# Attention and mixture of experts on one core: the key projections of batches 2 and 3 placed one turn earlier

## The chip, the cores and the metric

The kernel runs on one core of a Trainium2 chip. The metric is the device time of one execution in microseconds (us). Each program is executed several times and the median counts.

## The reference

```python
xn = _layernorm(x, axis=-1)                 # x: (4, 512, 128)
s = _L0_attn_ref(xn, ...)                   # 16 heads of 8, causal
g = _silu(_L0_ffn_ref(xn, gate_w, w1, w2))  # 16 experts, top 1, capacity 160
x = x + s * g
# inside the attention:
qk = x @ qk_w + qk_b
q, k = jnp.split(qk, 2, axis=-1)
v = x @ v_w
scores = einsum('bhqd,bhkd->bhqk', q, k) / sqrt(hd)      # then the causal mask
attn = softmax(scores, axis=-1)
new_attn = resid_gain * attn + skip_gain * eye - centre_gain * uniform
out = einsum('bhqk,bhkd->bhqd', new_attn, v) ... @ cproj_w
# inside the experts (tokens gathered by expert):
h = relu(einsum('ecd,edh->ech', dispatch, w1))           # 128 -> 512
expert_out = einsum('ech,ehd->ecd', h, w2)               # 512 -> 128
```

## The kernel before

The program is written by hand, engine by engine, and every engine walks through the same list of work. The list is made before any instruction is issued: `place(kind, arg, stage, turn)` (L79) enters a piece of work at a stage and a turn, and `stage_order(k)` (L162) writes out stage k as five turns (0 to 4). There are 16 stages that count, one for each group of four heads (four groups for each of the four batches), and some at either end.

A turn holds two kinds of attention scores, and behind them the pieces that were placed in it, in the order of the `place` calls:

- scores by query (kind `s1`, TensorE L811, with a mask by a second matmul, L883). They run eight turns ahead and serve only to find row maxima. VectorE takes the maxima (L1154 for one head, L1158 for two heads together), and three PSUM banks, `s1_bank`, go round.
- scores by key (kind `s2`, TensorE L911, `s2_bank`, two banks). ScalarE turns them into exponentials (`probs`, L731), GpSimd masks these (L627), and TensorE weighs the values with them (L955).
- placed pieces. All that lie in this text's path go through two PSUM banks, `mi_bank`, which are dealt out in turn: the uses are numbered in the order of the list (`uses`, L178), a use takes the bank of its number's parity, and `take` (L352) makes TensorE wait until the use two places before has been emptied.

The pieces of concern are these:

- the projection of the queries and of the keys of a batch, `("qk", (b, 0))` and `("qk", (b, 1))`: one float32 matmul of 512 columns on TensorE (L796). ScalarE then writes the bfloat16 part of it (`split_hi`, L684), VectorE the rest (`split_rest`, L1134) and gives the bank free. One stage later ScalarE writes the middle parts (L689), GpSimd the lowest (`split_lo`, L443), and SyncE places them by DMA in `stack` (L488), where batch b is first read in the scores by query, at turn 2 of stage 6 for batch 2 and of stage 10 for batch 3.
- an expert's first layer, `("hid", (e, 0))` and `("hid", (e, 1))`: four matmuls each in the profile (L1001), in a `mi_bank` each, emptied by ScalarE (L753).
- an expert's second layer, `("res", e)`: eight matmuls (L1011), emptied by VectorE (L1356). When it is done, SyncE loads the weights of expert e + 3 (L494, L495).
- row maxima to `stack`: VectorE splits them (L1264 to L1270), TensorE turns them (L985), ScalarE copies (L762), SyncE places them (L503).

In stage 3 (and stage 7) the query projection of batch 2 (3) is at turn 2, the second layer of expert 2 (8) at turn 3, and the key projection and then the first layer of expert 3 (9) at turn 4. The lines that set this:

```python
        at = (b - 1) * NG - 1
        place("qk", (b, 0), at, 2)
        place("qk", (b, 1), at, 4)
        ...
    ffn = [(1, 4)] + [(stage, turn) for stage in range(2, K) for turn in (1, 3, 4)]
        ...
        place("hid", (e, 0), *ffn[2 * e])
        place("hid", (e, 1), *ffn[2 * e])
        place("res", e, *ffn[2 * e + 1])
```

Of the kernel before, what the change touches and what calls it, by code (L numbers as in the profile page):

```python
# [21 lines left out]
def attention_moe_block(nc, x, qk_w, qk_b, v_w, cproj_w, resid_gain, skip_gain, centre_gain, gate_w, w1, w2, out):  # L22
# [56 lines left out]
    def place(kind, arg, stage, turn):  # L79
        tasks.setdefault(stage * ROUNDS + turn, []).append((kind, arg))  # L80
# [27 lines left out]
    for b in range(2, B):  # L108
        place("fill", b, 2 * b - 3, 3)
        at = (b - 1) * NG - 1  # L110
        place("qk", (b, 0), at, 2)
        place("qk", (b, 1), at, 4)
        place("qk_mid", b, at + 1, 0)
        place("qk_low", b, at + 1, 0)
        place("place", (b, 0), at + 1, 1)
        place("place", (b, 1), at + 1, 1)
# [1284 lines left out]
```

## Time and profile before

| | |
|---|---|
| median of 3 runs | 232.41 us (232.4 to 232.55) |
| the profiled execution's own time | 232.33 us |
| its span, first to last instruction | 230.6 us |
| mean granted TensorE clock | 0.977 |
| idle time of TensorE before L1001, put down to L1134 | 2.2 us, 2 times |

The span leaves out 1.7 us around it, which the device time counts. Busy time is a sum over an engine's instructions, and the chain of waits follows back from the last instruction what released what. In the chain a matmul counts only for the time by which it moved the end, so its figures are shorter than the durations in the timeline, in which matmuls overlap.

### The profile page before, as it was taken

What the parts mean: (1) busy time and instruction counts of PE and PEld (TensorE: products, weight loads), DVE (VectorE), ACT (ScalarE), POOL (GpSimd) and SP (SyncE); (2) the same over time, 40 slices, a digit from 0 to 9 for tenths busy, and PEclk for the clock granted to TensorE, in tenths of its full rate; (3) what the DMA queues carried; (4) which work ended last, traced back from release to release, by engine and by line L of the source; (5) the groups of instructions that cost most, each with busy time, mean ns of one, the idle gap of its engine ahead of it and who ended that gap; (6) DMA issues with size and microseconds to landing.
All of it is one profiled execution on the core that took longest, in us unless ns stands there. A gap on an engine that the chain in (4) does not pass through costs nothing.

```text
span 230.6 us, 4956 instructions
## 1 busy us (share of the span) xinstructions
PE 203.9 (88%) x1776; PEld 118.0 (51%) x1778; DVE 183.3 (79%) x559; ACT 136.9 (59%) x269; POOL 100.2 (43%) x134
## 2 busy tenths in 40 slices
PE   5977578769999998999999989999999998888981
PEld 1445323333656553665665645646566653444561
DVE  5893969897956985989799859897898798985574
ACT  3474213555587666746767657567577764578850
POOL 8009557787411518431523134313431326777123
PEclk9999979976999999999999999999999999999999
DMA  5879401647503205783334055932410002221014
GB/s 168 261 197 253 143 23 58 179 107 216 110 3 92 92 4 138 159 209 92 96 94 135 6 141 119 244 98 63 122 51 0 5 2 60 58 49 49 23 38 144
DMA packets 28905, 23.65 MB, mean 103 GB/s; under 512 B 2657, under 2 KB 25778, under 8 KB 28850
## 3 DMA queue, kind: packets, MB, share of 16 engines
q1 hardware_dynamic: 27824, 21.26, 35.1%
q0 software_dynamic: 1024, 2.07, 3.2%
q8 instruction: 14, 0.23, 0.5%
q14 instruction: 9, 0.07, 0.1%
q10 hardware_dynamic: 34, 0.01, 0.0%
HBM read 13.40 MB, written 4.72 MB: 79 GB/s over the span
## 4 chain that ended last, share of the span: by engine, by line
PE 64%; DVE 21%; ACT 5%; DMA 3%; issue 3%; SPq 1%; POOL 1%; DVEq 0%; POOLq 0%; ACTq 0%
PE o_bank L955 14%; PE s_bank L911 10%; PE mi_bank L1001 7%; PE s_bank L811 6%; DVE s_bank L1154 5%; PE mi_bank L1011 5%; PE s_bank L883 4%; PE mi_bank L796 3%; DMA stack<-mx_rows 3%; PE s_bank L783 3%; PE mi_bank L991 2%; PE mi_bank L974 2%; PE mi_bank L985 2%; DVE rest L1134 2%; ACT parts L684 2%
## 5 line engine op out<-in xcount | busy, mean ns | idle before, releaser
L731 ACT ACTIVATE probs<-s_bank 128x512 f32<-128x512 f32 x160 | 86.5, 594 | 36.3 <-PE s_bank L911 23.7
L1154 DVE CUSTOM_DVE_ANT_0 s_bank<-s_bank,causal 128x512 f32<-128x512 f32 (+1 forms) x128 | 77.8, 644 | 16.0 <-PE s_bank L811 15.8
L627 POOL TENSOR_SCALAR_AFFINE_SELECT probs<-probs 128x512 f32<-128x512 f32 x44 | 27.4, 634 | 82.4 <-ACT probs L731 82.4
L811 PE MATMUL s_bank<-stack 64*128 64x512 bf16 (+3 forms) x256 | 56.0, 309 | 5.2 <-DVE mx L1154 4.2
L911 PE MATMUL s_bank<-stack 64*128 64x128 bf16 (+3 forms) x256 | 48.6, 305 | 3.4 <-DMA stack<-mx_rows 2.1
L955 PE MATMUL o_bank<-probs,v_row 128*18 128x256 f32 (+3 forms) x512 | 41.4, 442 | 0.0
L1158 DVE TENSOR_REDUCE mx<-s_bank 128x2 f32<-128x256 f32 (+1 forms) x64 | 32.7, 553 | 1.8 <-PE s_bank L883 1.8
L911 PEld LDWEIGHTS s_bank<-stack 64*128 64x128 bf16 x256 | 15.4, 94 | 29.4 <-ACT probs L731 16.6
L811 PEld LDWEIGHTS s_bank<-stack 64*128 64x128 bf16 x256 | 19.3, 95 | 16.6 <-DVE mx L1154 12.0
L1001 PE MATMUL mi_bank<-slot_xT,w_sb 128*128 128x160 f32 x128 | 21.1, 304 | 2.5 <-DVE rest L1134 2.2
L955 PEld LDWEIGHTS o_bank<-probs,v_row 128*18 128x18 f32 x512 | 11.9, 97 | 19.0 <-issue 13.2
L1011 PE MATMUL mi_bank<-hid,w_sb 128*128 128x160 f32 x128 | 20.2, 301 | 0.7 <-DVE att_T L1306 0.7
L1001 PEld LDWEIGHTS mi_bank<-slot_xT,w_sb 128*128 128x128 f32 x128 | 18.1, 190 | 5.0 <-DVE rest L1134 2.7
L586 POOL DMA_INDIRECT slot_rows<-xn,idx x16 | 15.8, 988 | 8.6 <-issue 4.6
L594 POOL DMA_INDIRECT xn<-result_rows,idx x16 | 16.9, 1054 | 5.7 <-issue 4.6
L1011 PEld LDWEIGHTS mi_bank<-hid,w_sb 128*128 128x128 f32 x128 | 17.9, 190 | 1.3 <-DVE att_T L1306 1.2
L762 ACT ACTIVATE mx_rows<-mi_bank 12x512 bf16<-12x512 bf16 x16 | 9.4, 585 | 15.1 <-PE mi_bank L985 15.1
L753 ACT ACTIVATE hid<-mi_bank 128x320 f32<-128x320 f32 x32 | 13.7, 442 | 7.7 <-PE mi_bank L1001 6.9
L1154 DVE DVE_READ_ACCUMULATOR2_ANT mx<- 128x1 f32 x128 | 18.1, 141 | 0.0
L783 PE MATMUL s_bank<-causal,identb 128*128 128x512 bf16 x35 | 11.8, 468 | 3.0 <-POOL identb L557 2.8
L684 ACT ACTIVATE parts<-mi_bank,bias 128x512 bf16<-128x512 f32 x8 | 5.5, 687 | 15.0 <-PE mi_bank L796 15.0
L883 PE MATMUL s_bank<-causal,identb 128*128 128x256 bf16 x64 | 13.1, 287 | 0.0
(139 smaller groups left out, 271.7 us busy)
## 6 DMA issues: line engine op xcount, KB each, us to landing
w_sb<-in_L_ffn_w SPq DMA_DIRECT2D x32, 256.0 KB, 3.1
stack<-parts SPq DMA_DIRECT2D x24, 256.0 KB, 4.4
slot_sb<-slot_rows SPq DMA_DIRECT2D x5, 256.0 KB, 4.0
result_rows<-slot_sb SPq DMA_DIRECT2D x5, 256.0 KB, 2.4
x_sb<-in_L_attn_x SPq DMA_DIRECT2D x4, 256.0 KB, 4.0
out<-w_sb SPq DMA_DIRECT2D x3, 256.0 KB, 2.3
stack<-mx_rows SPq DMA_DIRECT2D x32, 6.0 KB
slot_rows<-in_L_attn_x SPq DMA_DIRECT2D x1, 256.0 KB, 7.5
```

The lines of the kernel that those rows point to most:

```text
L594: pool.indirect_dma_start(fg[:, t, :], None, result_rows, bass.IndirectOffsetOnAxis(ap=idx[:, t:t + 1].bitcast(U32), axis=0), bounds_check ...
L627: nc.gpsimd.affine_select(out=v, in_=v, compare_op=ALU.is_ge, fill=0.0, base=0, pattern=[[0, G], [1, P]], channel_multiplier=-1).then_inc( ...
L731: nc.scalar.activation(probs[:, k % 2, S2_ITEMS[at], :], scores_bank(n)[:, :], ACT.Exp, scale=SCALE).then_inc(s2_free, 1)
L783: nc.tensor.matmul(unused[:, :], identb[:, :], causal[:, :], start=True, stop=True)
L811: mm = nc.tensor.matmul(pt[:, j * w:(j + 1) * w] if len(blocks) > 1 else pt[:, 0:w], stack[rows, b, g * GP + j, 0, qt * P:(qt + 1) * P], s ...
L883: nc.tensor.matmul(diag, identb[:, :], neg, start=False, stop=True, skip_group_check=True)\
L911: mm = nc.tensor.matmul(pt[:, at:at + w], stack[rows, b, g * GP + j, 1, kb * P:(kb + 1) * P], stack[rows, b, g * GP + j, 0, kb * P:S], sta ...
L955: mm = nc.tensor.matmul(o_bank[32 * j:32 * j + 2 * BLK, kb * P:S], v_row[:, b * QT + kb, first:first + 2 * BLK], probs_of(k % 2, j, kb), s ...
L1001: mm = nc.tensor.matmul(m[:, j * CAP:(j + 1) * CAP], w1_sb[:, e % WR, at:at + P], slot_xT[:, e * CAP:(e + 1) * CAP], start=True, stop=True ...
L1011: mm = nc.tensor.matmul(m[:, 0:CAP], w2_sb[:, e % WR, c, :], hid[:, c, :], start=(c == 0), stop=(c == FC - 1))
L1154: nc.vector.tensor_tensor_reduce(bank, bank, causal[:, S - w:S], 1.0, NEG, ALU.add, ALU.max, mx[:, k % 2, half, j, qt:qt + 1]).then_inc(s1 ...
L1158: nc.vector.tensor_reduce(mx[:, k % 2, half, :, qt], scores, AX.X, ALU.max).then_inc(s1_free, 1)
```

## The change

For batches 2 and 3 the key projection is placed at turn 3 of stages 3 and 7, and no longer at turn 4. Since it is placed ahead of the experts' pieces in the code, it stands ahead of the second layer in turn 3, as it stood ahead of the next expert's first layer in turn 4.

```diff
@@ -109,7 +109,7 @@
         place("fill", b, 2 * b - 3, 3)
         at = (b - 1) * NG - 1
         place("qk", (b, 0), at, 2)
-        place("qk", (b, 1), at, 4)
+        place("qk", (b, 1), at, 3)
         place("qk_mid", b, at + 1, 0)
         place("qk_low", b, at + 1, 0)
         place("place", (b, 0), at + 1, 1)
```

On TensorE, stage 3, from the masks of turn 3 on, before the change (a row is a group of equal matmuls as the program issues them; an expert's piece is profiled as twice as many):

```order
L883 MATMUL s1_bank0<-causal,identb 128x256
L883 MATMUL s1_bank1<-causal,identb 128x256
L1011 MATMUL mi_bank1<-hid,w2_sb 128x160 [waits mi_free0,mi_free1]
L1011 MATMUL mi_bank1<-hid,w2_sb 128x160 x3
L911 MATMUL s2_bank0<-stack 128x256 [waits s2_free]
L911 MATMUL s2_bank0<-stack 128x256
L811 MATMUL s1_bank2<-stack 128x512 [waits s1_free]
L911 MATMUL s2_bank1<-stack 128x256 [waits s2_free]
L911 MATMUL s2_bank1<-stack 128x256
L811 MATMUL s1_bank0<-stack 128x384 [waits s1_free]
L796 MATMUL mi_bank0<-attn,wqk 128x512 [waits mi_free1,mi_free0]
L1001 MATMUL mi_bank1<-slot_xT,w1_sb 128x160 [waits mi_free1,w_ring0]
```

The same place with the change:

```order
L883 MATMUL s1_bank0<-causal,identb 128x256
L883 MATMUL s1_bank1<-causal,identb 128x256
L796 MATMUL mi_bank1<-attn,wqk 128x512 [waits mi_free1]
L1011 MATMUL mi_bank0<-hid,w2_sb 128x160 [waits mi_free0,mi_free1]
L1011 MATMUL mi_bank0<-hid,w2_sb 128x160 x3
L911 MATMUL s2_bank0<-stack 128x256 [waits s2_free]
L911 MATMUL s2_bank0<-stack 128x256
L811 MATMUL s1_bank2<-stack 128x512 [waits s1_free]
L911 MATMUL s2_bank1<-stack 128x256 [waits s2_free]
L911 MATMUL s2_bank1<-stack 128x256
L811 MATMUL s1_bank0<-stack 128x384 [waits s1_free]
L1001 MATMUL mi_bank1<-slot_xT,w1_sb 128x160 [waits mi_free1,w_ring0]
```

The key projection moves ahead of the second layer and of turn 4's scores, and the two change banks. Before, the second half of the first layer (the two matmuls behind the last row, in `mi_bank0`) took the bank of the keys; with the change it is the first half (`mi_bank1`), and the second half takes the bank of the second layer. Stage 7 reads the same with the banks exchanged.

On VectorE at the same place, as a difference:

```order
 L1158 TENSOR_REDUCE mx<-s_bank 128x2 x2
-L1356 COPY slot_xT<-mi_bank 128x160
-L1154 ISA s_bank,mx<-s_bank,causal 128x512
-L1154 ISA mx 128x1
-L1154 ISA s_bank,mx<-s_bank,causal 128x384
-L1154 ISA mx 128x1
-L1134 SCALAR_TENSOR_TENSOR rest<-mi_bank,bias,parts 128x512
+L1134 SCALAR_TENSOR_TENSOR rest<-mi_bank,bias,parts 128x512
+L1356 COPY slot_xT<-mi_bank 128x160
+L1154 ISA s_bank,mx<-s_bank,causal 128x512
+L1154 ISA mx 128x1
+L1154 ISA s_bank,mx<-s_bank,causal 128x384
+L1154 ISA mx 128x1
```

The rest of the keys moves ahead of the second layer's copy and of the two row maxima of turn 4. On ScalarE, likewise, the bfloat16 part of the keys (L684) moves ahead of the two exponentials of turn 4. GpSimd's order and SyncE's are the same; only the bank that the load of the next weights waits on is another.

## Rows read from the trace of the kernel before

**Rows 1.** The profile page: busy time by engine, its share of the span

```profile
PE 203.9 (88%) x1776; PEld 118.0 (51%) x1778; DVE 183.3 (79%) x559; ACT 136.9 (59%) x269; POOL 100.2 (43%) x134
```

**Rows 2.** The profile page: the chain that ended last, by engine

```profile
PE 64%; DVE 21%; ACT 5%; DMA 3%; issue 3%; SPq 1%; POOL 1%; DVEq 0%; POOLq 0%; ACTq 0%
```

**Rows 3.** Waits of the whole run: us in total, times, longest

```profile
PEld mi_bank L1001 <- DVE rest L1134: 2.7, 2, 1.3
...
PE mi_bank L1001 <- DVE rest L1134: 2.2, 2, 1.1
```

**Rows 4.** The chain, stage 3, turns 3 and 4: start, us, what

```profile
84.83 0.33 PE s_bank L883 x2
85.16 1.09 PE mi_bank L1011 x8
...
86.79 1.07 PE mi_bank L796 x2
...
87.89 0.70 ACT parts L684
...
88.67 0.76 DVE rest L1134
...
89.48 0.81 PE mi_bank L1001 x4
```

**Rows 5.** Stretches: us, busy us of PE, PEld, DVE, ACT, POOL, clock, DMA

```profile
85.16:90.29 5.13, 4.04 (x26) 2.74 (x27) 3.13 (x10) 2.69 (x6) 4.47 (x4) 1.00 0.45 117
90.29:94.42 4.13, 4.13 (x40) 2.13 (x43) 3.37 (x9) 3.65 (x8) 2.86 (x4) 1.00 0.24 61
110.48:113.39 2.91, 2.91 (x24) 2.33 (x25) 2.38 (x9) 2.01 (x5) 1.53 (x3) 1.00 0.13 25
132.38:137.51 5.13, 4.04 (x26) 2.74 (x27) 3.12 (x10) 2.69 (x6) 1.86 (x3) 1.00 0.41 117
```

**Rows 6.** The chain, stage 5, the first layer in turn 4

```profile
112.11 1.28 PE mi_bank L1001 x8
```

**Rows 7.** Timeline, stage 3: start, us, engine, line, what; idle before and its releaser

```profile
83.44 0.75 DVE L1134 SCALAR_TENSOR_TENSOR rest<-mi_bank,bias,parts 128x512 f32<-128x512 f32 x1 [0.20 <-ACT parts L684]
...
84.22 0.59 ACT L762 ACTIVATE mx_rows<-mi_bank 12x512 bf16<-12x512 bf16 x1 [0.88 <-PE mi_bank L985]
...
84.71 1.05 ACT L731 ACTIVATE probs<-s_bank 128x512 f32<-128x512 f32 x2
...
85.19 0.75 DVE L1158 TENSOR_REDUCE mx<-s_bank 128x2 f32<-128x256 f32 x2
...
86.28 0.33 DVE L1356 COPY slot_xT<-mi_bank 128x160 f32<-128x160 f32 x1 [0.35 <-PE mi_bank L1011]
...
86.64 0.70 DVE L1154 CUSTOM_DVE_ANT_0 s_bank<-s_bank,causal 128x512 f32<-128x512 f32 x1
...
87.77 0.14 DVE L1154 DVE_READ_ACCUMULATOR2_ANT mx<- 128x1 f32 x1
...
90.68 0.57 DVE L1154 CUSTOM_DVE_ANT_0 s_bank<-s_bank,causal 128x384 f32<-128x384 f32 x1 [1.26 <-PE s_bank L811]
```

**Rows 8.** Timeline, GpSimd and VectorE at the end of stage 3 and in stage 4

```profile
90.49 0.63 POOL L627 TENSOR_SCALAR_AFFINE_SELECT probs<-probs 128x512 f32<-128x512 f32 x1
...
92.39 2.28 POOL L443 TENSOR_TENSOR parts<-rest,parts 128x512 bf16<-128x512 f32 x2 [1.27 <-ACT parts L689]
...
94.04 0.66 DVE L1264 CAST mx_parts<-mx 128x16 bf16<-128x16 f32 x1
...
95.32 0.17 DVE L1268 CAST mx_parts<-mx_rest 128x16 bf16<-128x16 f32 x1
```

**Rows 9.** Waits of SyncE's queue over the whole run: us in total, times, longest

```profile
SPq L488 <- ACT parts L689: 7.9, 3, 3.6
```

**Rows 10.** Timeline, SyncE's queue and TensorE's weight loads, stages 4 and 5

```profile
98.22 1.57 SPq L503 DMA_DIRECT2D stack<-mx_rows  x2
...
103.32 0.09 PEld L911 LDWEIGHTS s_bank<-stack 64*128 64x128 bf16 x1 [0.17 <-issue]
```

## The prediction

> **What bounds the kernel now.** I read the page first. TensorE is busy for 88% of the span and VectorE for 79% [rows 1], and the chain that ended last lies on TensorE for 64% and on VectorE for 21% [rows 2]. The granted clock is 1.00, the 2.4 GHz level, in every stretch used below [rows 5], so nothing here hangs on the clock. The kernel runs mostly at TensorE's pace, and a wait on TensorE in the middle of it moves the end.
>
> Then the list of waits. Two waits of TensorE at L1001, an expert's first layer, end with L1134, the rest of a projection: 2.2 us together, 1.1 us each, and 1.3 us before the weight load that goes ahead of the matmul [rows 3]. The chain shows one of them in stage 3 [rows 4]: the key projection ends on the chain at 86.79 + 1.07 = 87.86, ScalarE writes its first part (87.89, 0.70), VectorE the rest (88.67, 0.76), and at 89.48 TensorE goes on with the second half of the first layer. That half wants the PSUM bank in which the keys lie. The chain leaves TensorE there, so nothing else covers that time. Stage 7 has the other: its stretch from the second layer to the end of turn 4 lasts 5.13 us with 4.04 us of TensorE in it, as in stage 3 [rows 5].
>
> The third view sets the price. Stage 5 has the same turns 3 and 4 without a key projection, and takes 2.91 us from the second layer to the end of turn 4, with TensorE busy for all of it [rows 5]. So the key projection costs stages 3 and 7 5.13 - 2.91 = 2.22 us each. Of this 1.07 us is the matmul on the chain [rows 4], and 1.15 us is the wait that it causes.
>
> **The change, part by part.** No instruction is added or removed. On TensorE the projection goes ahead of the second layer. Its 1.07 us stays. What changes is the distance from the keys to the work that wants their bank: the second layer (1.09) and turn 4's scores (86.79 - 85.16 - 1.09 = 0.54), 1.63 us in all, now lie between the projection and the first layer [rows 4].
>
> I laid out stage 3 anew from the end of turn 3's masks, 84.83 + 0.33 = 85.16 [rows 4]. Keys to 86.23, second layer to 87.32, scores of turn 4 to 87.86. From the end of the projection to the work released by the rest it took 89.48 - 87.86 = 1.62 us [rows 4], so now the bank comes free for TensorE at 86.23 + 1.62 = 87.85. TensorE gets there at 87.86. That is a tie, with 0.01 us to spare. Behind the scores the whole first layer took 1.28 us on the chain of stage 5 [rows 6], hence 89.14, against 89.48 + 0.81 = 90.29 before: 1.15 us less. If TensorE has to wait after all and the first half takes 0.81 us as after the wait [rows 4], the end is 87.85 + 0.81 + half of 1.09 = 89.2, or 1.08 less. I take 1.1 us a stage, and the two stages together give **-2.2 us**.
>
> What the tie rests on, one by one:
>
> - *Bank of the keys.* They now take the query's bank, freed by the rest of the query at 83.44 + 0.75 = 84.19 [rows 7]. TensorE wants it at 85.16: 0.97 us to spare, no wait.
> - *Bank of the second layer.* It is now that of the turned maxima, which ScalarE empties by 84.22 + 0.59 = 84.81 [rows 7]. Wanted at 86.23: no wait.
> - *ScalarE.* The first part of the keys is now queued behind turn 3's exponentials, which end at 84.71 + 1.05 = 85.76 [rows 7], and ahead of turn 4's, which can't start before TensorE's scores behind 87.32. It runs from about 86.3 to 87.0 in a gap. Cost nothing. Without this gap the whole sum goes.
> - *VectorE.* It ends turn 3's maxima at 85.94 [rows 7], then stands at the rest until ScalarE is done, and takes it at about 87.05 to 87.80. Behind it in the queue are now the second layer's copy (0.33) and the two maxima of turn 4, from 86.64 to 87.91, 1.27 us [rows 7]. They end at 87.80 + 0.33 + 1.27 = 89.4 or so. The maxima of the next turn came 90.68 - 90.29 = 0.39 us behind TensorE's turn start, after 1.26 us of idle time [rows 7], so they are now possible at 89.14 + 0.39 = 89.53. VectorE is ready 0.1 us earlier. The first bank of turn 4 comes free at 88.13 + 0.70 = 88.8, and TensorE wants it for the second score of turn 0, after 89.14. The copy frees the second half's bank at 88.13, and that half comes at about 87.86 + 0.73 = 88.6. All three are near, and none holds TensorE.
> - *ScalarE behind turn 4* has the order of work that stage 5 has, and there the next turn follows without a wait [rows 5].
> - *GpSimd.* In stage 3 it fills the tile of batch 3 and then masks until 90.49 + 0.63 = 91.12 [rows 8], and this does not move with TensorE. Behind it stand the lowest parts of batch 2, which began at 92.39 [rows 8] and would now be wanted at 91.29. There are 0.17 us to spare.
> - *SyncE's queue.* The second layer ends 1.07 us later, so the weights of the expert three on are loaded 1.07 us later in time; they are wanted in stage 5 (9). The first DMA of the batch's parts, behind that load in the queue, slips with it, by less than the 3.6 us for which SyncE at the longest waits for the middle parts [rows 9]. The placing of row maxima in stage 4 was issued from 98.22 to 99.79 and its reader came at 103.32 [rows 10], 3.5 us later.
> - *The parts' reader* is in stage 6 (10); an earlier key part gains nothing there.
>
> Behind turn 4 everything follows from TensorE: the stretch after it has TensorE busy for all of its 4.13 us while VectorE works 3.37 [rows 5]. So I let the gain through to the end: 232.33 - 2.2 = 230.1 for the profiled execution, and 230.2 for the median, which is 0.08 us above it.
>
> **A rule weighed against a row.** The split of maxima in stage 4 shows a cast of 0.66 us that takes 0.17 us elsewhere, and it ends at 94.70, when GpSimd ends the lowest parts at 94.67 [rows 8]. So VectorE was held there until GpSimd was done. The Trainium skill, "SBUF — State Buffer", section "Who interferes with whom", states that the port pair the two engines share is an exclusive lock and the loser waits for the whole instruction. By that rule the rest of the keys (one input in PSUM) would be untouched by the fills beside which it now runs, and each 0.1 us by which the lowest parts start later against VectorE would add 0.1 us to the split. In stage 3 the rest took 0.76 us [rows 4] in a stretch in which GpSimd was busy for 4.47 us of 5.13 [rows 5], so the sum stays the same by row and by rule. What the rule adds is a rival.
>
> **The rivals.**
>
> *Half the gain.* The tie goes the wrong way by a half of a microsecond a stage: VectorE's queue is now rest, copy, maxima, and if ScalarE's part starts 0.3 us late, the first half, the second half and turn 0's score each find their bank a little late. In stage 3 GpSimd's lowest parts can add to it by holding the split (this is the lock named above). For it: three margins of 0.0 to 0.4 us. Against it: each delay is of the same cause, so they don't add up, and VectorE has 5.13 - 3.13 = 2.0 us idle in the stretch [rows 5]. With 0.55 us kept a stage: 232.4 - 1.1 = 231.3.
>
> *No gain.* VectorE, not TensorE, sets the pace from stage 4 on, and what TensorE wins is handed back as a wait for `s1_bank`. In the two stretches together VectorE works 3.13 + 3.37 = 6.5 us of 9.26 [rows 5]; with 1.1 us less it is 6.5 of 8.2. It would need 8.2. The time would be 232.4.
>
> *Slower.* The rest of the keys stands at the head of VectorE's queue and waits, and the maxima behind it free the banks of TensorE's scores. One mechanism, with its point: the first bank of turn 4 comes free at 88.8 and is wanted at about 89.3, so a first part that is late by 0.5 us begins to cost, and by 0.5 + 1.1 = 1.6 us it has eaten the gain. That is so if ScalarE writes it at 88.6 and not 87.0, for instance if turn 3's exponentials ended at 87.9 and not 85.76 [rows 7]. If it were 2 us late in both stages, each would lose 0.4 us: 233.2. Nothing in the rows makes ScalarE that late.
>
> That the change doesn't do what it says is excluded by the order: the keys do stand ahead of the second layer on all engines.
>
> **How the numbers follow.** A measurement of this kernel can tell about 0.2% or 0.46 us from no change. I give 0.78 to the forecast, 0.10 to half the gain, 0.07 to none and 0.05 to slower. So faster 0.88, same 0.07, slower 0.05. The likeliest time is 230.2 us. The forecast's own bounds are 1.15 us a stage and a little (the first weight load behind a wait took 0.2 us more, and both could vanish), 229.8, and 0.8 us a stage, 230.8. Taking in most of the case of half the gain, the range is 229.8 to 231.3.
>
> **What the profile should show.** The waits of L1001 for L1134 are gone or under 0.2 us. From the end of turn 3's masks to the end of turn 4 stages 3 and 7 last about 4.0 us and not 5.13. L1134 starts about 1.1 us behind the end of turn 3's maxima, and VectorE idles there instead of before stage 4. L684 lies between the exponentials of turns 3 and 4. Stage 4 is as long as before. I am wrong if TensorE has new waits for L1154 in turns 0 and 1 of stages 4 and 8, if L1001 still waits for over 0.5 us, if L443 starts late and the split of stage 4 is held for longer, or if the two stretches are shorter and the gain is given back further on.

## The result, and the profile after

Against the runs of the kernel before, the changed kernel's ratio is 0.9876, 95% interval 0.9843 to 0.991: 8 executions from 229.16 to 232.65 us, median 230.1. The interval lies wholly below 1: it is faster. Here and below an execution that took over 1.5% more than the fastest of its kernel, as the one of 232.65 us did, stays out of the ratios, and out of the ranges and lines through executions. Applied to 232.41 us the ratio gives 229.5 us, below the range that was given; the interval runs from 228.8 to 230.3 us and takes in the forecast of 230.2. The profiled execution took 229.88 us against 232.33 before, a ratio of 0.9895.

The page of the changed kernel, busy time by engine, and the first layer's group with its idle time:

```profile
PE 203.6 (89%) x1778; PEld 118.0 (52%) x1778; DVE 182.7 (80%) x559; ACT 137.2 (60%) x269; POOL 100.0 (44%) x134
...
L1001 PE MATMUL mi_bank<-slot_xT,w_sb 128*128 128x160 f32 x128 | 20.8, 304 | 0.5 <-ACT slot_xT L748 0.4
```

The wait for L1134 [rows 3] is no longer in the list of waits, and TensorE's idle time before L1001 is 0.5 us and has another releaser. The chain of the changed kernel at the place of [rows 4] (start, us, what):

```profile
84.85 0.33 PE s_bank L883 x2
85.18 0.86 PE mi_bank L796 x2
86.04 1.09 PE mi_bank L1011 x8
...
87.67 0.09 issue
87.76 1.32 PE mi_bank L1001 x8
89.09 0.48 PE s_bank L911 x2
```

From the end of the masks to the end of turn 4 it is 89.09 - 85.18 = 3.91 us, where it was 90.29 - 85.16 = 5.13 [rows 4, 5]: 1.22 us less. Stage 7 gives the same to 0.01 us. The two stretches after the change (columns as in [rows 5]):

```profile
85.18:89.09 3.91, 3.82 (x26) 2.72 (x27) 2.94 (x10) 2.80 (x6) 3.25 (x4) 1.00 0.24 43
131.15:135.06 3.91, 3.82 (x27) 2.72 (x27) 2.94 (x10) 2.81 (x6) 1.67 (x3) 1.00 0.21 49
```

The timeline of ScalarE, VectorE and GpSimd there, in the changed kernel:

```profile
86.08 0.69 ACT L684 ACTIVATE parts<-mi_bank,bias 128x512 bf16<-128x512 f32 x1 [0.30 <-PE mi_bank L796]
86.86 0.75 DVE L1134 SCALAR_TENSOR_TENSOR rest<-mi_bank,bias,parts 128x512 f32<-128x512 f32 x1 [0.91 <-ACT parts L684]
...
88.89 0.14 DVE L1154 DVE_READ_ACCUMULATOR2_ANT mx<- 128x1 f32 x1
...
89.48 0.57 DVE L1154 CUSTOM_DVE_ANT_0 s_bank<-s_bank,causal 128x384 f32<-128x384 f32 x1 [0.45 <-PE s_bank L811]
...
90.50 0.64 POOL L627 TENSOR_SCALAR_AFFINE_SELECT probs<-probs 128x512 f32<-128x512 f32 x1
...
91.19 2.27 POOL L443 TENSOR_TENSOR parts<-rest,parts 128x512 bf16<-128x512 f32 x2
```

The rest in the kernel before, with the idle time of VectorE ahead of it:

```profile
88.67 0.75 DVE L1134 SCALAR_TENSOR_TENSOR rest<-mi_bank,bias,parts 128x512 f32<-128x512 f32 x1 [0.76 <-ACT parts L684]
```

VectorE now idles 0.91 us before the rest and 0.45 us before the next turn's maximum, in place of 0.76 us and 1.26 us [rows 7]; it is ready before TensorE. GpSimd's last mask ends at 91.14 and the lowest parts begin at 91.19, which is 1.2 us earlier than before, as is all of stage 4: they are not held up.

To compare executions I cut each trace at two marks on the chain: the first layer of expert 2 (79.87 before, 79.88 after) and the second layer of expert 14 (183.95, 181.49), the last second layer that the chain lists. The three pieces before the change:

```profile
0.00:79.87 79.87, 65.47 (x456) 34.54 (x459) 62.43 (x209) 40.22 (x80) 42.31 (x58) 0.94 0.51 137
79.87:183.95 104.08, 100.69 (x918) 61.23 (x918) 87.06 (x262) 69.31 (x139) 34.74 (x54) 1.00 0.39 98
183.95:230.60 46.65, 37.74 (x406) 22.24 (x405) 33.80 (x90) 27.41 (x51) 23.11 (x23) 0.99 0.19 52
```

and after it:

```profile
0.00:79.88 79.88, 65.63 (x458) 34.52 (x459) 62.34 (x209) 40.21 (x80) 42.18 (x58) 0.94 0.51 137
79.88:181.49 101.61, 100.23 (x919) 61.23 (x918) 86.61 (x262) 69.53 (x139) 34.74 (x54) 1.00 0.39 101
181.49:228.10 46.61, 37.75 (x407) 22.25 (x405) 33.80 (x90) 27.43 (x51) 23.10 (x23) 0.98 0.20 52
```

The middle piece is 2.47 us shorter, the other two are the same to 0.04 us. From here on "the stretch" is this middle piece. It is the better measure: the granted clock is 1.00 in it, and two traces of one kernel agree in it within 0.02 us.

### The profile page after: what moved, and what is told of

It reads as the page before. It is cut to its first block, busy times and chain, and to the rows that moved or that the text cites. A ratio compares the mean times of both kernels' runs of the same rounds, so it can differ in the third digit from the quotient of the medians.

```text
span 228.1 us, 4958 instructions
## 1 busy us (share of the span) xinstructions
PE 203.6 (89%) x1778; PEld 118.0 (52%) x1778; DVE 182.7 (80%) x559; ACT 137.2 (60%) x269; POOL 100.0 (44%) x134
## 4 chain that ended last, share of the span: by engine, by line
PE 65%; DVE 21%; ACT 4%; DMA 3%; issue 3%; SPq 1%; POOL 1%; POOLq 0%; DVEq 0%; ACTq 0%
PE o_bank L955 15%; PE s_bank L911 10%; PE mi_bank L1001 8%; PE s_bank L811 7%; DVE s_bank L1154 5%; PE mi_bank L1011 5%; PE s_bank L883 4%; PE mi_bank L796 3%; DMA stack<-mx_rows 3%; PE s_bank L783 3%; PE mi_bank L991 2%; PE mi_bank L974 2%; PE mi_bank L985 2%; DVE attn L1296 1%; SPq L503 1%
## 5 line engine op out<-in xcount | busy, mean ns | idle before, releaser
L1001 PE MATMUL mi_bank<-slot_xT,w_sb 128*128 128x160 f32 x128 | 20.8, 304 | 0.5 <-ACT slot_xT L748 0.4
L1001 PEld LDWEIGHTS mi_bank<-slot_xT,w_sb 128*128 128x128 f32 x128 | 17.9, 190 | 2.0 <-issue 1.3
L684 ACT ACTIVATE parts<-mi_bank,bias 128x512 bf16<-128x512 f32 x8 | 5.5, 687 | 15.4 <-PE mi_bank L796 15.4
```

What stands on the lines that cost most here:

```text
L1001: mm = nc.tensor.matmul(m[:, j * CAP:(j + 1) * CAP], w1_sb[:, e % WR, at:at + P], slot_xT[:, e * CAP:(e + 1) * CAP], start=True, stop=True ...
```

## The experiments

### The two kernels once more: e1 and e2

e1 is the changed kernel, e2 the kernel before, with no edit.

> The changed kernel itself, timed once more. The two traces differ by 2.45 us (232.33 against 229.88, ratio 0.9895), all of it in the two stretches of stages 3 and 7. Theory A: that is the whole gain, and the ratio 0.9876 of the first timing is its lower side; then this one gives 0.987 to 0.992 and a profiled time of 229.7 to 230.1. Rival B: a part of the gain, about 0.4 us, lies outside the two stretches and shows only over many executions; then the ratio is again 0.988 or less, time 229.6 or less.

> The kernel before, timed against itself: what a ratio means here. Theory A: 0.998 to 1.002, with single executions spread by 1% or more, which is then the noise in which the 0.4 us lie. Rival B would need this spread to be under 0.2%.

e1: ratio 0.9903 (0.9871 to 0.9935), profiled 229.84 us. e2: 0.9987 (0.9951 to 1.0023). Single executions of the kernel before went from 230.73 to 234.13 us (31 of them). In the traces the stretch is 101.63 us for e1 and 104.07 us for e2: -2.45 and -0.01 against 104.08. So theory A holds, and the 0.4 us by which the first timing went further are within what a timing of this kernel tells. The spread has a visible partner. A straight line through time over mean granted clock has 0.9 us for 0.01 of clock (-92 us per unit over the 31 executions of before, whose clocks average 0.968). At a clock of 0.970 it gives 232.6 us for the kernel before. Such lines through the executions of the changed kernel give 230.2 us from the first timing and 230.25 us from e1. That is 2.3 to 2.4 us of gain at one clock.

### One batch at a time: e7 and e8

```diff
-        place("qk", (b, 1), at, 3)
+        place("qk", (b, 1), at, 3 if b == 2 else 4)   # e7; b == 3 in e8
```

> Only batch 2's keys moved (stage 3). Theory A: 1.22 us, 231.1 us, stage 3 as in the changed kernel and stage 7 as before. Rival F (GpSimd's fill in stage 3 takes a part back): under 1.0 us here.

> Only batch 3's keys moved (stage 7, where GpSimd has no fill). Theory A: 1.23 us, 231.1 us. Rival F: 1.4 us or more here and under 1.0 in the one with batch 2.

Both stretches are 102.86 us, -1.22 each. The gain is additive, and GpSimd's fill in stage 3 took nothing back; rival F is out. The timed ratios, 0.995 (0.9918 to 0.9981) and 0.9974 (0.9937 to 1.001), can't tell the two apart. Both profiled executions, 231.81 and 232.34 us, are longer than the sum says, and the piece behind the stretch tells why. In e8:

```profile
182.68:230.60 47.92, 39.19 (x406) 22.75 (x405) 33.73 (x90) 27.46 (x51) 23.09 (x23) 0.96 0.19 51
```

It took 47.92 us at a clock of 0.96 against 46.65 at 0.99 before. The clock was granted lower there in the traces of e3, e7 and e8, and in none of the other eleven, which include other placements of the same work; I have not found what it goes with.

### Where in turns 3 and 4 the keys stand: e5 and e4

e5 puts them in turn 3 behind the second layer, e4 in turn 4 behind the first layer.

```diff
-        place("qk", (b, 1), at, 3)
...
         place("hid", (e, 1), *ffn[2 * e])
+        if e in (3, 9):                                # e4
+            place("qk", (2 + e // 8, 1), *ffn[2 * e])
         place("res", e, *ffn[2 * e + 1])
+        if e in (2, 8):                                # e5
+            place("qk", (2 + e // 8, 1), *ffn[2 * e + 1])
```

> Keys in turn 3 as in the change, but behind the second layer. Theory A by its arithmetic: from the end of turn 3's masks 1.09 (second layer) + 0.86 (keys) + 0.54 (scores) + 0.73 (first half of the first layer) = 3.22 us; the keys' bank comes free 1.62 us behind the keys, at 3.57, then 0.81 for the second half: 4.38 against 5.13 us before, 0.75 us a stage, 230.8 us, with L1001 waiting for L1134 by 0.2 to 0.4 us each. Rival D (any place in turn 3 gives the whole gain, because what counts is to be out of turn 4): 229.9 us.

e5's stretch is 102.58 us, -1.50 or 0.75 a stage, which is theory A's figure. The chain of e5, and below it what waited for L1135 (the rest; the edit shifts lines by one):

```profile
87.54 0.87 PE mi_bank L797 x2
...
90.03 0.81 PE mi_bank L1002 x4
```

```profile
PEld mi_bank L1002: 1.2, 2
PE mi_bank L1002: 0.7, 2
```

The first half of the first layer lies ahead of the second row, so TensorE had work for 1.27 us behind the keys. The second half started 90.03 - 87.54 - 0.87 = 1.62 us behind the projection, as in the kernel before, and TensorE waited 0.35 us each time. Distance to the work that wants the bank decides, not the turn. Rival D is out. (Timed: 0.9941, 0.9902 to 0.9981.)

> Keys stay in turn 4 but stand behind the first layer of expert 3 (9), so nothing on TensorE wants their bank for a long time. If only TensorE's wait for the bank matters, this gains 1.36 us a stage, 229.6 us. Rival C: the keys' parts then stand on ScalarE ahead of turn 0's exponentials and on VectorE ahead of turn 0's maxima, both start about 1 us later, and TensorE waits for them in turns 0 and 1: 230.5 to 232.0 us, with new waits of L811 or L911.

e4's stretch is 103.08 us, -1.00 and not the -2.7 of TensorE's wait alone. The weight load of the keys there, and the chain of e4:

```profile
87.11 0.30 PEld L797 LDWEIGHTS mi_bank<-attn,wqk 128*128 128x128 f32 x2 [0.24 <-ACT hid L754]
```

```profile
87.11 1.14 PE mi_bank L797 x2
...
88.28 0.70 ACT parts L685
...
89.07 0.75 DVE rest L1135
89.82 0.47 DVE s_bank L1155
90.29 0.06 DVE mx L1155
90.35 0.46 DVE s_bank L1155
...
90.92 0.39 PE s_bank L812 x2
```

The keys cost 1.14 us here, since their own bank, that of the first layer's first half, is emptied by ScalarE only just before and their weight load waits for it. Behind them the chain leaves TensorE again, by the same ScalarE and VectorE pieces. This time nobody wants the keys' bank, but VectorE does the rest ahead of turn 0's maxima, and TensorE's scores at 90.92 wait for a maximum. Rival C holds. (Timed: 0.9955, 0.9914 to 0.9996.)

### VectorE's place alone: e6

```diff
         place("qk", (b, 1), at, 3)
+        place("k_rest", b, at, 4)
...
-                elif kind == "qk":
+                elif kind == "qk" and not (arg[0] >= 2 and arg[1] == 1):
                     split_rest(*arg)
+                elif kind == "k_rest":
+                    split_rest(arg, 1)
```

> TensorE and ScalarE as in the changed kernel; only VectorE does the keys' rest (L1134) behind turn 4's two maxima, where it had it before. Theory A (the bank's release decides): the maxima end at about 89.0 us of the timeline, the rest at 89.8, and the first half of the first layer waits 2 us: stages 3 and 7 last about 2.0 us longer than in the changed kernel each, 233.8 us. Rival E (the gain comes from TensorE's own order, the shorter weight load and fewer changes between kinds of matmul, and VectorE's place is of little account): under 230.5 us.

TensorE and ScalarE are as in the changed kernel, and the gain turns into a loss: profiled 235.92 us, ratio 1.0076 (1.0019 to 1.0134), stretch 107.75 us, 3.67 longer than before and 6.14 longer than changed. Two rows of e6's timeline:

```profile
88.55 0.75 DVE L1135 SCALAR_TENSOR_TENSOR rest<-mi_bank,bias,parts 128x512 f32<-128x512 f32 x1
...
89.45 1.32 PE L1002 MATMUL mi_bank<-slot_xT,w_sb 128*128 128x160 f32 x8 [1.88 <-DVE rest L1135]
```

Rival E is out: the release of the bank is what counts. The rest begins 1.69 us later than in the changed kernel, and the wait is 1.88 us, near the 2.0 I had. The loss is 3.07 us a stage, though, and these stretches of e6 hold the rest:

```profile
87.00:89.40 2.40, 0.57 (x7) 0.26 (x6) 2.20 (x6) 1.08 (x2) 2.40 (x2) 1.00 0.54 134
89.40:92.00 2.60, 2.55 (x16) 1.38 (x20) 0.79 (x3) 1.63 (x4) 1.65 (x2) 0.79 0.63 179
92.00:94.80 2.80, 2.80 (x18) 0.86 (x11) 1.00 (x5) 2.27 (x5) 1.88 (x2) 0.58 0.04 12
```

TensorE was busy for 0.57 us of 2.40, and then the granted clock fell to 0.79 and 0.58 on average over the next two stretches, in which the changed kernel had 1.00. The weighing of values at 91.46, 0.99 us on the chain in the changed kernel, took 1.85 us at a granted clock of 0.50, the lower level of 1.2 GHz. From the end of turn 3's masks to the end of turn 4 e6 lost 1.78 us against the changed kernel, and from there to the next masks, where TensorE has no wait, 1.59 us more (3.76 against 2.17). That is 3.37 us, and 3.35 in stage 7, where the clock fell sooner; 0.30 us of each came back ahead of the next first layer. One of e6's executions took 232.56 us at a mean clock of 0.985; the other four that count took 235.71 us or more at 0.964 or less.

### One turn earlier still: e3, and what held it: e9 and e10

```diff
-        place("qk", (b, 1), at, 3)
+        place("qk", (b, 1), at, 2)                          # e3, e9
-        place("fill", b, 2 * b - 3, 3)
+        place("fill", b, 1 if b == 2 else 6, 3)             # e9, e10
```

> Keys one more turn ahead, at turn 2 directly behind the queries. Theory A (TensorE pays only for the bank and for an exposed weight load): the keys cost 0.86 us on the chain, turn 3's second layer and turn 4's first layer find their banks free, and the 0.13 us a stage that the first layer still waits in the changed kernel goes: 232.33 - 2 x 1.36 = 229.6 us. Rival C (ScalarE and VectorE have no gap at turn 2, since they have the query's parts there): turn 3's scores or the turned maxima wait for a bank, 230.0 to 231.0.

e3's stretch is 102.07 us, -2.01, and so less than the change's -2.47 (timed 0.9907, 0.9873 to 0.9942). Turns 3 and 4 behave as theory A has it: no wait before the first layer, 1.28 us for it. What is missing is lost in stage 4. The timeline of e3:

```profile
89.72 1.80 POOL L563 MEMSET stack<- 128x2048 f32 x1
...
91.48 0.63 POOL L627 TENSOR_SCALAR_AFFINE_SELECT probs<-probs 128x512 f32<-128x512 f32 x1
...
92.09 2.28 POOL L443 TENSOR_TENSOR parts<-rest,parts 128x512 bf16<-128x512 f32 x2
92.82 0.45 DVE L1264 CAST mx_parts<-mx 128x16 bf16<-128x16 f32 x1
...
93.30 1.09 DVE L1266 TENSOR_TENSOR mx_rest<-mx,mx_parts 128x16 f32<-128x16 f32 x1
...
95.34 0.38 PE L985 MATMUL mi_bank<-identb,mx_parts 128*12 128x128 bf16 x4 [0.72 <-DVE mx_parts L1270]
```

The keys on TensorE at turn 2 delay turn 3's scores by 0.86 us and with them GpSimd's masks and the fill behind them. The lowest parts start at 92.09, 0.9 us later than in the changed kernel, and end at 94.37. VectorE's 16-column subtraction takes 1.09 us instead of 0.17 and ends at 94.39, and TensorE waits 0.72 us. This is the rule that the prediction weighed, with VectorE held to the end of GpSimd's instruction (the Trainium skill, "SBUF — State Buffer", section "Who interferes with whom"); the trace agrees to 0.02 us.

> Keys at turn 2 as in e3, and GpSimd's fill for batch 3 moved from stage 3 to stage 6. In e3 stage 3 was 0.14 us shorter than in the changed kernel, but in stage 4 TensorE waited 0.72 us for the split of maxima, because GpSimd, still at the fill and a late mask, began the lowest parts 0.9 us later. Theory G (the fill and the hold of VectorE behind it cost that): stage 4's wait goes, e3's -2.01 us from the first layer of expert 2 to the second layer of expert 14 becomes -2.7 us. Rival H (keys at turn 2 make the split late by themselves, through ScalarE and VectorE in turn 3): still -2.0 us.

> The changed kernel with the same move of the fill. Theory G: in the changed kernel the lowest parts began within 0.1 us of their data, so the fill cost nothing there and this stays at -2.45 us over the same stretch. Rival: the fill did cost something in stage 3 and this gains 0.2 us or more.

e9's stretch is 101.23 us, -2.85, and the 0.72 us wait is gone: theory G. e10's is 101.48 us, -2.60. That is 0.13 us better than the change, neither nothing nor the 0.2 of its rival. Stages 3 and 4 of e10 run exactly as in the changed kernel; the 0.13 us come between 120 and 126 us of the timeline, in stage 6, where the fill now is. GpSimd and one small VectorE product on the chain, in the changed kernel:

```profile
122.16 0.63 POOL L627 TENSOR_SCALAR_AFFINE_SELECT probs<-probs 128x512 f32<-128x512 f32 x1 [0.91 <-ACT probs L731]
...
122.50 0.34 DVE L1285 TENSOR_TENSOR recg<-rec,gains 128x32 f32<-128x32 f32 x1
```

and in e10:

```profile
121.51 1.80 POOL L560 MEMSET stack<- 128x2048 f32 x1
...
122.82 0.19 DVE L1285 TENSOR_TENSOR recg<-rec,gains 128x32 f32<-128x32 f32 x1
```

In the changed kernel the product ends at 122.84, just behind the mask beside it at 122.79: the hold again. In e10 the fill keeps the mask back until 125.01, and beside the fill the product takes 0.19 us. So the gain has nothing to do with the keys. e9 has the same 0.19 us there, and it is what e9 gained beyond twice 1.36 us. Timed, e9 is 0.9889 (0.984 to 0.9938) and e10 0.9861 (0.9798 to 0.9923).

### The lowest parts away from the split: e11 and e12

```diff
-        place("qk_low", b, at + 1, 0)
+        place("qk_low", b, at + 1, 3)
         place("place", (b, 0), at + 1, 1)
-        place("place", (b, 1), at + 1, 1)
+        place("place", (b, 1), at + 1, 4)
```

e11 has this on e9, e12 on e10.

> Keys at turn 2, fill moved, and the lowest parts (L443) moved from turn 0 to turn 3 of stages 4 and 8, with their DMAs at turn 4, away from the split of maxima. Theory G: the casts of the split go from 0.65 and 0.55 us to 0.17, the 0.22 us for which TensorE waits for VectorE behind them goes in both stages: -3.1 us over the stretch. Rival: GpSimd's parts now hold something else (the masks of turn 4, which TensorE wants at turn 2 of the next stage), or VectorE was not what TensorE waited for: -2.7 us or less.

> The changed kernel with the fill and the lowest parts moved. Theory G: -2.45 - 0.4 = -2.9 us over the stretch; rival: -2.45 us.

Stretches of 101.26 us (-2.82) for e11 and 101.55 us (-2.53) for e12: nothing gained over e9 and e10. The hold did go from the split, and TensorE reached the next first layer 0.28 us earlier in e12 than in e10, counted from the first mark. But the one behind it on the chain came 0.04 us later than in e10. Between the two lies VectorE's subtraction of the means (L1312). In e12:

```profile
99.17 2.27 POOL L443 TENSOR_TENSOR parts<-rest,parts 128x512 bf16<-128x512 f32 x2
...
101.40 0.63 POOL L627 TENSOR_SCALAR_AFFINE_SELECT probs<-probs 128x512 f32<-128x512 f32 x1
101.56 1.02 DVE L1312 TENSOR_TENSOR attn<-attn,att_T 128x512 f32<-128x512 f32 x1
```

and in e10:

```profile
99.62 0.63 POOL L627 TENSOR_SCALAR_AFFINE_SELECT probs<-probs 128x512 f32<-128x512 f32 x1 [0.97 <-ACT probs L731]
...
101.12 0.69 DVE L1312 TENSOR_TENSOR attn<-attn,att_T 128x512 f32<-128x512 f32 x1
```

The lowest parts themselves are done at 101.44, before the subtraction starts. But they keep a mask back from 99.62 to 101.40, and beside this mask the subtraction takes 1.02 us and not 0.69. It does so in stage 8 too. The delay has moved from one VectorE instruction to another, and both lie on the chain that TensorE waits for. Timed: 0.9875 (0.9825 to 0.9926) and 0.9862 (0.9811 to 0.9912). By the stretch e9 is the best of all, 0.38 us below the change; the timings can't tell them apart.

## Why the prediction was right and where it was wrong

**The bound and the wait: right.** TensorE's wait for the keys' bank was on the path, twice, and its removal reached the end in full: the pieces ahead of and behind the stretch are the same, and e7 and e8 each give half. e5, at a distance of 1.27 us for a release that takes 1.62, gave the 0.75 us a stage of the same arithmetic, and e6 took the gain away by the release alone.

**The sum: too small, by one term.** This is the step that failed. The prediction says of the projection "Its 1.07 us stays". It took 0.86 us. The weight loads of the projection, in the kernel before and behind it in the changed kernel, and below them the changed kernel's load of the first layer:

```profile
86.72 0.30 PEld L796 LDWEIGHTS mi_bank<-attn,wqk 128*128 128x128 f32 x2 [0.21 <-issue]
```

```profile
84.91 0.30 PEld L796 LDWEIGHTS mi_bank<-attn,wqk 128*128 128x128 f32 x2
...
87.73 1.11 PEld L1001 LDWEIGHTS mi_bank<-slot_xT,w_sb 128*128 128x128 f32 x8 [0.34 <-issue]
```

Before, behind the scores of turn 4, the load starts at 86.72, together with the matmul itself, and stands open by 1.07 - 0.86 = 0.21 us on TensorE. In its new place it starts at 84.91, under the masks that run to 85.18, and nothing stands open. The first layer, now the first behind the scores, bears the open load instead; that one was already counted, in the 1.28 us from stage 5. So 0.21 us a stage was counted twice. The prediction knew of 0.2 us for such a load, but only as an allowance in its lower bound. The wait was worth 5.13 - 1.09 - 0.54 - 0.86 - 1.28 = 1.36 us and not 1.15. e5 has 0.87 us for the projection behind the second layer, where its load is not open either.

**The tie: as laid out.** A tie with 0.01 us to spare was forecast, with the keys at 1.07. With them at 0.86 the bank comes free at the same distance, and the part between is the same 1.63 us; TensorE stood for 0.09 us and the first layer took 1.32 us instead of 1.28. The profile names no releaser for the 0.09 us, but in e3, where the bank has long been free, they are gone and the first layer takes 1.28 us. So 1.36 became 1.22 us. The two stages gave 2.45 us, where 2.2 was forecast. The other 0.4 us down to 229.5 did not come again in e1 and lie in the spread of the timing.

**The queues.** ScalarE wrote the first part in the gap at 86.08 to 86.77 and VectorE had the maxima of turn 4 done by 89.03, before the next at 89.48: both as laid out. GpSimd's spare of 0.17 us shrank to 0.05, as the gain was larger than forecast, and was just enough. In e3, where it was used up, the cost was 0.72 us, so this term was rightly named as a rival and its price was real.

**Slower, through VectorE's queue.** It did not happen in the change. e6 and e4 make it happen. The price I gave such a case, 0.4 us of loss a stage for a first part that is 2 us late, counted only turn 0's bank and left out two things. One is the keys' bank itself, with its 0.01 us to spare: in e6, where the rest came 1.69 us later, TensorE waited 1.88 us. The other is the clock.

**The range: its lower end was wrong for a reason of its own.** The forecast's best bound was set at 229.8 us by terms of the sum, 0.08 us below the time of the profiled execution. That left no room for the spread of the timing itself: the intervals here reach 0.3 to 0.6% to either side, more than the 0.2% that the prediction took as what a timing can tell, and e1 and the first timing, the same kernel, gave 0.9903 and 0.9876.

## What to carry to other kernels

A piece that leaves its result in a shared bank should stand as far ahead of the next user of that bank as its release takes, here 1.62 us, and the release runs through the queues of the engines that empty it; lay out those queues too. When a matmul is moved, price it behind its new neighbour and check that no exposed weight load is counted with both. An engine that idles (GpSimd here) can still hold the pace by a late start, and moving a piece also moves what is queued behind it, which may then collide with another victim.

## What the runs showed that was not expected

- A wait of 1.9 us on TensorE cost 3.07 us in e6: the granted clock fell behind it to 0.79 and 0.58 over 5.4 us.
- Two executions of one kernel differ by up to 3.4 us (230.73 to 234.13), at about 0.9 us for 0.01 of mean granted clock. In the stretch of 104 us with the clock at 1.00 two traces agree within 0.02 us.
- A 16-column subtraction on VectorE took 1.09 us instead of 0.17 beside GpSimd. The same kind of hold, 0.15 us of it, was on the chain in stage 6 all along, beside a mask, and went away by accident when a fill kept the mask back.
